# A graph-network layer on one core: c2 added to the node rows by VectorE in the output ring, the last scaling done by ScalarE

## The chip, the core and the metric

The kernel runs on one core of one Trainium2 chip. The core has a matrix engine (TensorE, "PE", with its weight loads shown as "PEld"), a vector engine (VectorE, "DVE"), an activation engine (ScalarE, "ACT"), GpSimd ("POOL"), a synchronising engine that issues DMAs ("SP"), and 16 DMA engines. Each engine works through its own instructions in their order and waits for the others at semaphores. The metric is device time in microseconds, lower is better.

## What is computed

x has 100,000 rows of 128 floats; src and dst are 50,000 edges, sorted by dst. Cut to what matters:

```python
msg = relu(concat(h[src], h[dst], w) @ W1 + b1) @ W2 + b2      # per edge
agg = segment_max(msg, dst);  agg = where(deg > 0, agg, 0)     # per node
upd = relu(concat(h, agg) @ U1 + c1) @ U2 + c2
out = layernorm(h + upd)          # (z - mean) / sqrt(var + 1e-5)
```

The change concerns the last two lines: z = h + relu(...) @ U2 + c2, and its layer norm.

## The kernel before

The work goes in 98 steps. A step has 512 edges and 1024 nodes; the nodes are two halves, b = 0 and b = 1, of four tiles of 128 nodes. Edges run ahead of nodes: in turn t of the loop the edges of step t are worked on and the nodes of step t − 4 (DELAY = 4). `run` writes out the first eight turns, puts turns 8 to 91 in a hardware loop of 21 passes with four turns each, and writes out the last ten, t = 92 to 101. Turns 4 to 97 have edges and nodes together; the last four have nodes only. Every engine has its own `iteration(i, u)`, written by hand, and the order in these functions is the order in which the engine works. There is no scheduler.

PE in one turn: the edges' first layer (`message_hidden`, L601 and L603), the node transposes of half 1 (L595), the node's first layer of half 0 (`node_hidden`, L623 and L626), the edges' second layer (`messages`, L607), the edges' share of the update (`edge_share`, L616), the second node layer of half 0 (`node_updates`, L637 and L639), `node_hidden` of half 1, the transposes of the next edges and nodes (L586, L595), and `node_updates` of half 1. `node_updates` first multiplies a block of ones with c23, three bf16 parts of c2 in three rows (L637, 512 columns), so that c2 stands in PSUM, and then adds hn @ U2 (L639, four tiles). It waits for hn, which ACT writes (`node_relu`, L731).

DVE in one turn: the running maximum over the edges' messages (L968), `residual` of half 0 (z = pZn + xn at L991, four bn_stats at L995, four bn_aggr at L1000), `match` of half 0 of the next nodes (L978, L981), `normalise` of half 0 (reciprocal of the root at L1007, then four tiles (z − mean) × rstd at L1010), `residual` of half 1, `weigh` for the next edges (L959, with the edge weights), `match` of half 1, `normalise` of half 1.

ACT in one turn: the gather indices for later edges (L684), the edges' relu (`edge_relu`, L707), the root of the variance of half 1 of the nodes before (L735), xnT of half 1 (L727), hn of half 0 (L731), `share_rows` (the copy of pAU at L713, a small copy at L715, and the DMA issue at L717), `biased_max` (L722), hn of half 1 (L731), the root of half 0 (L735), and the copies of the next transposes (L702, L703, L727). The names with u or b at the end are ring slots: xn (node rows in) and on (rows out) have R = 4 slots, pZn two PSUM banks.

SP loads xn two steps ahead, loads the windows of the edges' shares (agw), and stores a slot of on when both halves are normalised (norm_ok). At the start it also takes the three bf16 parts of c2 to DRAM and back into c23.

Of the kernel before, what the change touches and what calls it, by code (L numbers as in the profile page):

```python
# [5 lines left out]
P = 128  # L6


def build(nc, x, src, dst, edge_weight, W1, b1, W2, b2, U1, c1, U2, c2, out):
# [36 lines left out]
    with ExitStack() as ctx:  # L46
# [3 lines left out]
        def sem(name):  # L50
            return ctx.enter_context(nc.semaphore(name))

        mask_d = nc.dram_tensor("mask_d", (EP + 1,), bf16).ap()
        ws_d = nc.dram_tensor("ws_d", (EP,), f32).ap()
        part_d = nc.dram_tensor("part_d", (3, D), bf16).ap()
        src_d, dst_d = (nc.dram_tensor(n, (E, 1), i32).ap() for n in ("src_d", "dst_d"))
# [8 lines left out]
        ident = sb("ident", [P, P])  # L65
        row2 = sb("row2", [1, D])
        part2 = sb("part2", [1, 3, D], bf16)
        w1w = sb("w1w", [P, 1])
        c23 = sb("c23", [P, G * D], bf16)
        ones = sb("ones", [P, P], bf16)  # L70

# [66 lines left out]
        std = sb("std", [P, 2, G])  # L138
        rstd = sb("rstd", [P, 2, G])

        late_i = sb("late_i", [P, 1], i32)
# [17 lines left out]
        consts_ok = sem("consts_ok")  # L159
        zeroed = sem("zeroed")  # L160
        ident_ok = sem("ident_ok")
        weights_in = sem("weights_in")
        rows_in = sem("rows_in")
        dst_in = sem("dst_in")
# [5 lines left out]
        scratch_ok = sem("scratch_ok")  # L170
        parts_ok = sem("parts_ok")
        parts_out = sem("parts_out")
        parts_in = sem("parts_in")
        scratch_out = sem("scratch_out")
# [24 lines left out]
        near_ok = sem("near_ok")  # L199
        lm_ok = sem("lm_ok")  # L200
        added = sem("added")
        stat_ok = sem("stat_ok")
        var_ok = sem("var_ok")
        std_ok = sem("std_ok")
        rstd_ok = sem("rstd_ok")
        norm_ok = sem("norm_ok")
        iota_ok = sem("iota_ok")
# [54 lines left out]
        def _(sp):  # L262
# [23 lines left out]

            sp.dma_start(row2[0:1, :], c2.rearrange("(a d) -> a d", a=1)).then_inc(rows_in, 16)
            for t, a in ((w1a, W1[0:D, :]), (w1b, W1[D:2 * D, :]), (w2, W2[:, :]), (u1b, U1[D:2 * D, :]),
                         (u1a, U1[0:D, :]), (u2, U2[:, :])):
                sp.dma_start(t[:, :], a).then_inc(weights_in, 16)  # L290
            for t, a in ((b1c, b1), (b2c, b2), (c1c, c1)):
                sp.dma_start(t[:, :], a.rearrange("(d a) -> d a", a=1)).then_inc(weights_in, 16)
            sp.dma_start(w1w[:, :], W1[2 * D:2 * D + 1, :].rearrange("a d -> d a")).then_inc(weights_in, 16)

# [50 lines left out]
            def store(i, u):  # L345
# [9 lines left out]
                else:  # L355
                    sp.dma_start(out[ds(step * NB, NB), :].rearrange("(b p g) d -> p b g d", b=2, p=P),
                                 on[:, u].rearrange("p (b g) d -> p b g d", b=2)).then_inc(on_out[u], 16)

            sp.wait_ge(zeroed, 1)
            sp.wait_ge(parts_ok, 1)  # L360
            sp.dma_start(part_d.rearrange("(o c) d -> o (c d)", o=1),
                         part2[0:1].rearrange("p c d -> p (c d)")).then_inc(parts_out, 16)
            sp.wait_ge(parts_out, 16)
            sp.dma_start(c23[0:3, :].rearrange("c (g d) -> c g d", g=G),
                         part_d.rearrange("c (a d) -> c a d", a=1).broadcast_to([3, G, D])).then_inc(parts_in, 16)
            sp.wait_ge(scratch_out, 16 * 3)
# [29 lines left out]
        def _(pool):  # L396
            pool.memset(ident[:, :], 0.0).then_inc(ident_ok, 1)
            pool.memset(c23[:, :], 0.0).then_inc(zeroed, 1)
            pool.wait_ge(ident_ok, 1)
# [147 lines left out]
        def _(pe):  # L547
# [84 lines left out]
            def node_updates(i, u, b):  # L632
                n = 2 * (R * i + u) + b
                pe.wait_ge(hn_ok, n + 1)
                if not (isinstance(i, int) and n < 2):
                    pe.wait_ge(added, n - 1)
                nc.tensor.matmul(pZn[b][:, :], ones[:, :], c23[:, :], start=True, stop=False)  # L637
                for j in range(G):
                    last = nc.tensor.matmul(pZn[b][:, j * P:(j + 1) * P], hn[:, b, j * P:(j + 1) * P], u2[:, :],  # L639
                                            start=False, stop=(j == G - 1))  # L640
                last.then_inc(n_z, 1)
# [31 lines left out]
            pe.wait_ge(weights_in, 16 * NW)  # L673
            pe.wait_ge(parts_in, 16)
            run(pe, iteration)
# [3 lines left out]
        def _(act):  # L679
# [53 lines left out]
            def root(i, u, b):  # L733
                act.wait_ge(var_ok, 2 * (R * i + u) + b + 1)
                nc.scalar.activation(std[:, b, :], mv[:, b, :, 1], ACT.Sqrt, bias=eps[:, :]).then_inc(std_ok, 1)  # L735

            def iteration(i, u):
                node, node_next, node_past = at(i, u, -DELAY), at(i, u, 1 - DELAY), at(i, u, -DELAY - 1)
                edge_next, edge_past = at(i, u, 1), at(i, u, -1)
                if real(*at(i, u, R)):  # L740
                    gather_rows(*at(i, u, R))
                if real(i, u):
                    edge_relu(i, u)
                if real(*node_past):
                    root(*node_past, 1)
                if real(*node):
                    node_rows_T(*node, 1)
                    node_relu(*node, 0)
                if real(*edge_past):
                    if isinstance(i, int) and R * i + u == 1:  # L750
                        act.wait_ge(tables_ok, 3)
                    share_rows(*edge_past)
                if real(i, u):
                    biased_max(i, u)
                if real(*node):
                    node_relu(*node, 1)
                    root(*node, 0)
                if real(*edge_next):
                    edge_rows_T(*edge_next)
                if real(*node_next):  # L760
                    node_rows_T(*node_next, 0)

            edge_rows_T(0, 0)
            act.wait_ge(weights_in, 16 * NW)
            run(act, iteration)
            root(*at(0, 0, STEPS - 1), 1)

            act.wait_ge(flag_ok, 2)
# [11 lines left out]
        def _(dve):  # L780
# [23 lines left out]
            nc.vector.memset(tally[:, 1:2], 1.0)  # L804
            nc.vector.memset(mask0[:, :], NEG)
            nc.vector.memset(ones[:, :], 1.0).then_inc(consts_ok, 1)

            def three_parts(parts, rest):

                for a, part in enumerate(parts):  # L810
                    link(nc.vector.tensor_copy(part, rest))
                    if a < 2:
                        link(nc.vector.tensor_tensor(rest, rest, part, ALU.subtract))

# [73 lines left out]
            table(2, ends_t[:, 1, :], pXdH)  # L888
            dve.wait_ge(rows_in, 16)
            three_parts([part2[:, a] for a in range(3)], row2[:, :])  # L890
            dve.nop(nofuse=True)
            dve.sem_inc(parts_ok, 1)

            link(nc.vector.scalar_tensor_tensor(out=ldf[:, :], in0=flat[1], scalar=float(-SKIP), in1=lastf[:, :],
# [77 lines left out]
            def match(i, u, b):  # L972
# [3 lines left out]
                if not (isinstance(i, int) and n < 2):  # L976
# [6 lines left out]
                                        ALU.is_equal).then_inc(lm_ok, 1)  # L983

            def residual(i, u, b):
                z = on[:, u, b * G:(b + 1) * G, :]
                n = 2 * (R * i + u) + b
                dve.wait_ge(n_z, n + 1)
                if b == 0 and reused(i):
                    dve.wait_ge(on_out[u], 16 * i)  # L990
                nc.vector.tensor_tensor(z, pZn[b][:, :].rearrange("p (g d) -> p g d", g=G),  # L991
                                        xn[:, u, b * G:(b + 1) * G, :], ALU.add).then_inc(added, 1)
                dve.wait_ge(added, n + 1)
                for g in range(G):
                    last = nc.vector.bn_stats(stats[:, b, g, :], z[:, g, :])  # L995
                last.then_inc(stat_ok, 1)
                dve.wait_ge(stat_ok, n + 1)
                dve.nop(nofuse=True)
                for g in range(G):
                    last = nc.vector.bn_aggr(mv[:, b, g, :], stats[:, b, g, :])  # L1000
                last.then_inc(var_ok, 1)

            def normalise(i, u, b):
                z = on[:, u, b * G:(b + 1) * G, :]
                n = 2 * (R * i + u) + b
                dve.wait_ge(std_ok, n + 1)
                nc.vector.reciprocal(rstd[:, b, :], std[:, b, :]).then_inc(rstd_ok, 1)  # L1007
                dve.wait_ge(rstd_ok, n + 1)
                for g in range(G):
                    last = nc.vector.tensor_scalar(z[:, g, :], z[:, g, :], mv[:, b, g, 0:1], rstd[:, b, g:g + 1],  # L1010
                                                   ALU.subtract, ALU.mult)
                last.then_inc(norm_ok, 1)

            def iteration(i, u):
# [9 lines left out]
                if real(*node):  # L1024
                    normalise(*node, 0)
                    residual(*node, 1)
                if real(*edge_next):
                    weigh(*edge_next)
                if real(*node_next):
                    match(*node_next, 1)  # L1030
                if real(*node):
                    normalise(*node, 1)

            locate()
            dve.wait_ge(weights_in, 16 * NW)
            weigh(0, 0)
            run(dve, iteration)


# [20 lines left out]
```

## Time and profile before

| | |
|---|---|
| median of 3 runs | 1163.25 us (1161.76 to 1163.85) |
| the profiled execution, time | 1163.21 us |
| the profiled execution, span in the trace | 1161.5 us |
| PE busy | 1097.6 us (94%) |
| DVE busy | 1003.6 us (86%) |
| POOL busy | 766.0 us (66%) |
| ACT busy | 580.3 us (50%) |

The span is from the first instruction to the last one; the time has 1.7 us more around it. Busy shares are means over the whole span, so they don't say which engine is waited for; the chain of waits and the order in time do.

### The profile page before, as it was taken

Reading aid. Unit: us, or ns where it says so; the run is one execution under the profiler, and the core shown is the slowest. Engines: PE = TensorE matmul, PEld = TensorE weight load, DVE = VectorE, ACT = ScalarE, POOL = GpSimd, SP = SyncE. Lnnn points to the kernel's source line nnn. Section 1 sums busy time; section 2 is a strip of 40 time slices with the busy share of each in tenths; the row PEclk is TensorE's granted clock in tenths of the full one; section 3 lists DMA queues with packets and bytes.
Section 4 is the critical chain, followed back from the end, with each engine's and each line's share of the span. In section 5 each row is a group of like instructions: output and inputs, shape, how many; then the busy total and the mean of one; then the engine's idle time right before and its main releaser. Section 6 shows DMA issues by size and latency. Waiting matters only on the chain.

```text
span 1161.5 us, 27882 instructions
## 1 busy us (share of the span) xinstructions
PE 1097.6 (94%) x6730; PEld 839.7 (72%) x6730; DVE 1003.6 (86%) x3410; ACT 580.3 (50%) x1275; POOL 766.0 (66%) x795
## 2 busy tenths in 40 slices
PE   1779999999999999999999999999999999999982
PEld 1457777777777777777777777777777777777762
DVE  5548988989999989999999999998999999999884
ACT  0145555555555555555555555555555555555531
POOL 6777777777777776776776766766766767764000
PEclk9899999999999999999999999999999999999997
DMA  6259988988888888888888888888888888888661
GB/s 177 69 140 258 256 244 263 262 242 264 253 245 262 247 251 257 245 248 259 248 244 251 257 251 249 253 254 245 254 258 239 256 258 244 254 255 241 190 174 58
DMA packets 276445, 272.23 MB, mean 234 GB/s; under 512 B 35325, under 2 KB 201239, under 8 KB 276415
## 3 DMA queue, kind: packets, MB, share of 16 engines
q1 hardware_dynamic: 197469, 194.17, 58.0%
q0 software_dynamic: 25088, 51.43, 15.2%
q10 hardware_dynamic: 53858, 26.29, 8.1%
q8 instruction: 10, 0.16, 0.1%
q14 instruction: 20, 0.16, 0.0%
HBM read 194.28 MB, written 77.48 MB: 234 GB/s over the span
## 4 chain that ended last, share of the span: by engine, by line
PE 91%; DVE 4%; ACT 1%; DMA 1%; issue 1%; POOL 1%; SPq 0%; ACTq 0%; DVEq 0%; POOLq 0%
PE pZn L639 15%; PE pHn L626 14%; PE pHn L623 14%; PE pM L607 8%; PE pAU L616 7%; PE pXdH L601 7%; PE pXdH L603 7%; PE pXn L595 7%; PE pZn L637 4%; PE pXs L586 4%; PE pXdH L586 4%; DVE stats L995 1%; DMA xd<-in_x_dram,gi 1%; DVE on L1010 1%; DVE on L991 1%
## 5 line engine op out<-in xcount | busy, mean ns | idle before, releaser
L440 POOL DMA_INDIRECT xs<-in_x_dram,gi x392 | 387.4, 988 | 177.1 <-issue 113.9
L440 POOL DMA_INDIRECT xd<-in_x_dram,gi x392 | 374.1, 954 | 119.6 <-issue 115.6
L626 PEld LDWEIGHTS pHn<-lm,agw 128*128 128x128 f32 x1568 | 205.9, 192 | 93.7 <-issue 93.7
L1010 DVE TENSOR_SCALAR on<-on,mv,rstd 128x128 f32<-128x128 f32 x784 | 221.0, 363 | 7.1
L639 PEld LDWEIGHTS pZn<-u,hn 128*128 128x128 f32 x1568 | 206.0, 192 | 7.2
L707 ACT ACTIVATE h<-h,b1c 128x512 f32<-128x512 f32 x98 | 70.8, 722 | 278.3 <-DVE h L959 278.3
L626 PE MATMUL pHn<-lm,agw 128*128 128x128 f32 x1568 | 206.6, 275 | 0.0
L639 PE MATMUL pZn<-u,hn 128*128 128x128 f32 x1568 | 206.6, 275 | 0.0
L623 PE MATMUL pHn<-xnT,u1a 128*128 128x512 f32 x392 | 200.6, 594 | 0.0
L991 DVE TENSOR_TENSOR on<-pZn,xn 128x512 f32<-128x512 f32 x196 | 135.1, 689 | 52.6 <-PE pZn L639 41.9
L731 ACT ACTIVATE hn<-pHn,c1c 128x512 f32<-128x512 f32 x196 | 134.8, 688 | 87.0 <-PE pHn L626 83.7
L995 DVE BATCH_NORM_STATS2 stats<-on 128x6 f32<-128x128 f32 x784 | 170.9, 281 | 6.7
L981 DVE TENSOR_TENSOR lm<-node_f,near 128x512 f32<-128x512 f32 x196 | 136.2, 695 | 6.8
L616 PEld LDWEIGHTS pAU<-u1b,aggb 128*128 128x128 f32 x784 | 102.8, 192 | 46.4 <-issue 46.4
L595 PEld LDWEIGHTS pXn<-ident,xn 128*128 128x128 f32 x784 | 94.7, 141 | 49.6 <-issue 49.6
L968 DVE TENSOR_TENSOR_SCAN agg<-mk,agg,pM 128x512 f32<-128x512 bf16 x97 | 123.4, 1272 | 6.3 <-PE pM L607 6.3
L595 PE MATMUL pXn<-ident,xn 128*128 128x128 f32 x784 | 117.6, 273 | 0.0
L727 ACT COPY xnT<-pXn 128x512 f32<-128x512 f32 x196 | 114.3, 583 | 0.0
L607 PE MATMUL pM<-h,w 128*128 128x512 f32 x196 | 104.4, 614 | 7.3 <-ACT h L707 7.3
L601 PE MATMUL pXdH<-xdT,w1b 128*128 128x512 f32 x196 | 101.8, 601 | 5.1 <-ACT xdT L702 5.1
L713 ACT COPY agu<-pAU 128x512 f32<-128x512 f32 x98 | 57.5, 586 | 94.3 <-PE pAU L616 94.3
L616 PE MATMUL pAU<-u1b,aggb 128*128 128x128 f32 x784 | 103.3, 275 | 0.0
(104 smaller groups left out, 1139.9 us busy)
## 6 DMA issues: line engine op xcount, KB each, us to landing
agw<-agu_d SPq DMA_DIRECT2D x784, 64.5 KB
xn<-in_x_dram SPq DMA_DIRECT2D x98, 512.0 KB
out_dram<-on SPq DMA_DIRECT2D x97, 512.0 KB
agu_d<-agu ACTq DMA_DIRECT2D x98, 258.0 KB
wb<-ws_d SPq DMA_DIRECT2D x98, 256.0 KB
mk<-mask_d SPq DMA_DIRECT2D x98, 128.0 KB
xs<-in_x_dram,gi POOLq DMA_INDIRECT x392
xd<-in_x_dram,gi POOLq DMA_INDIRECT x392
```

What stands on the lines that cost most here:

```text
L440: pool.indirect_dma_start(rows[:, u, j, :], None, x[:, :], bass.IndirectOffsetOnAxis(ap=gi[:, u, k, j:j + 1], axis=0)).then_inc(gathered[u ...
L595: last = nc.tensor.transpose(pXn[:, j * P:(j + 1) * P], xn[:, u, b * G + j, :], ident[:, :])
L601: nc.tensor.matmul(pXdH[:, :], w1b[:, :], xdT[:, :], start=True, stop=False)
L607: nc.tensor.matmul(pM[:, :], w2[:, :], h1[:, :], start=True, stop=True).then_inc(e_msg, 1)
L616: last = nc.tensor.matmul(pAU[:, j * P:(j + 1) * P], aggb[:, j * P:(j + 1) * P], u1b[:, :], start=True, stop=True)
L623: nc.tensor.matmul(pHn[:, :], u1a[:, :], xnT[:, b, :], start=True, stop=False)
L626: last = nc.tensor.matmul(pHn[:, :].rearrange("p (g j q) -> p j g q", j=G, q=P // G)[:, j], agw[:, u, b * G + j, 0:D], lm[:, b * G + j, :] ...
L639: last = nc.tensor.matmul(pZn[b][:, j * P:(j + 1) * P], hn[:, b, j * P:(j + 1) * P], u2[:, :], start=False, stop=(j == G - 1))
L981: nc.vector.tensor_tensor(lm[:, b * G:(b + 1) * G, :], node_f[:, b * G:(b + 1) * G, :], near[:, b, :].rearrange("p (g a) -> p g a", a=1).b ...
L991: nc.vector.tensor_tensor(z, pZn[b][:, :].rearrange("p (g d) -> p g d", g=G), xn[:, u, b * G:(b + 1) * G, :], ALU.add).then_inc(added, 1)
L995: last = nc.vector.bn_stats(stats[:, b, g, :], z[:, g, :])
L1010: last = nc.vector.tensor_scalar(z[:, g, :], z[:, g, :], mv[:, b, g, 0:1], rstd[:, b, g:g + 1], ALU.subtract, ALU.mult)
```

## The change

`node_updates` no longer multiplies ones with c23; its four products start the PSUM bank themselves. c2 is loaded once, broadcast to all partitions (c2b, 128 × 128 floats). A new DVE function `shift_rows` writes xn + c2b for all 1024 nodes of a step into the ring slot of on, behind `match` of half 1, one turn ahead of that step's `residual`; `residual` then adds pZn to what stands there. DVE's `normalise` becomes `scales`: the reciprocal, and one small instruction for offset = −mean × rstd. The scaling itself, rstd × z + offset for four tiles, becomes four ACT instructions with two per-partition operands each (`normalise` in ACT's block). For half 0 they stand at the end of ACT's turn; for half 1 they stand in the next turn, between `share_rows` and `biased_max`. The three parts of c2, their DMAs and the constants for them are gone.

```diff
@@ PE: node_updates
-                nc.tensor.matmul(pZn[b][:, :], ones[:, :], c23[:, :], start=True, stop=False)
                 for j in range(G):
                     last = nc.tensor.matmul(pZn[b][:, j * P:(j + 1) * P], hn[:, b, j * P:(j + 1) * P], u2[:, :],
-                                            start=False, stop=(j == G - 1))
+                                            start=True, stop=True)
@@ ACT
+            def normalise(i, u, b):
+                act.wait_ge(offset_ok, 2 * (R * i + u) + b + 1)
+                for g in range(G):
+                    z = on[:, u, b * G + g, :]
+                    last = nc.scalar.activation(z, z, ACT.Identity, bias=offset[:, b, g:g + 1],
+                                                scale=rstd[:, b, g:g + 1])
+                last.then_inc(norm_ok, 1)
...
                     share_rows(*edge_past)
+                if real(*node_past):
+                    normalise(*node_past, 1)
                 if real(i, u):
                     biased_max(i, u)
...
                 if real(*node_next):
                     node_rows_T(*node_next, 0)
+                if real(*node):
+                    normalise(*node, 0)
@@ DVE
+            def shift_rows(i, u):
+
+                dve.wait_ge(xn_in[u], 16 * (i + 1))
+                if reused(i):
+                    dve.wait_ge(on_out[u], 16 * i)
+                nc.vector.tensor_tensor(on[:, u, :, :], xn[:, u, :, :],
+                                        c2b[:, :].rearrange("p (a d) -> p a d", a=1).broadcast_to([P, J, D]), ALU.add
+                                        ).then_inc(shifted, 1)
...
-                if b == 0 and reused(i):
-                    dve.wait_ge(on_out[u], 16 * i)
+                if b == 0:
+                    dve.wait_ge(shifted, R * i + u + 1)
                 nc.vector.tensor_tensor(z, pZn[b][:, :].rearrange("p (g d) -> p g d", g=G),
-                                        xn[:, u, b * G:(b + 1) * G, :], ALU.add).then_inc(added, 1)
+                                        z, ALU.add).then_inc(added, 1)
...
-            def normalise(i, u, b):
-                z = on[:, u, b * G:(b + 1) * G, :]
+            def scales(i, u, b):
+
                 n = 2 * (R * i + u) + b
                 dve.wait_ge(std_ok, n + 1)
                 nc.vector.reciprocal(rstd[:, b, :], std[:, b, :]).then_inc(rstd_ok, 1)
                 dve.wait_ge(rstd_ok, n + 1)
-                for g in range(G):
-                    last = nc.vector.tensor_scalar(z[:, g, :], z[:, g, :], mv[:, b, g, 0:1], rstd[:, b, g:g + 1],
-                                                   ALU.subtract, ALU.mult)
-                last.then_inc(norm_ok, 1)
+                nc.vector.scalar_tensor_tensor(out=offset[:, b, :], in0=mv[:, b, :, 0], scalar=-1.0,
+                                               in1=rstd[:, b, :], op0=ALU.mult, op1=ALU.mult).then_inc(offset_ok, 1)
...
                 if real(*node_next):
                     match(*node_next, 1)
+                    shift_rows(*node_next)
                 if real(*node):
-                    normalise(*node, 1)
+                    scales(*node, 1)
```

Where this puts the new instructions is seen best on two engines, in a turn inside the hardware loop. On ACT, before, from the copy of pAU (L713) to the root of half 0 (names in brackets are the semaphores waited for):

```order
L713 COPY agu<-pAU 128x4x128 [waits agu_out2,e_au]
L715 ISA
L715 COPY agu<-ld_t 128x4
L717 ISA [waits agu_ok]
L717 DMA agu_d<-agu 128x4x129
L722 ACTIVATE aggb<-agg,b2c 128x512 [waits agg_ok]
L731 ACTIVATE hn<-pHn,c1c 128x512 [waits n_h]
L735 ACTIVATE std<-mv,eps 128x4 [waits var_ok]
```

On ACT now, the same stretch; line numbers are those of the changed kernel, where L698, L707, L716 and L720 are the old L713, L722, L731 and L735:

```order
L698 COPY agu<-pAU 128x4x128 [waits agu_out2,e_au]
L700 ISA
L700 COPY agu<-ld_t 128x4
L702 ISA [waits agu_ok]
L702 DMA agu_d<-agu 128x4x129
L726 ACTIVATE on<-on,offset,rstd 128x128 [waits offset_ok]
L726 ACTIVATE on<-on,offset,rstd 128x128 x3
L707 ACTIVATE aggb<-agg,b2c 128x512 [waits agg_ok]
L716 ACTIVATE hn<-pHn,c1c 128x512 [waits n_h]
L720 ACTIVATE std<-mv,eps 128x4 [waits var_ok]
```

Four instructions of 128 × 128 now stand between the DMA issue and the two activations that follow it, the second of which writes hn of half 1. On DVE, before, from `weigh` to the running maximum of the next turn:

```order
L959 SCALAR_TENSOR_TENSOR h<-wb,w1w,pXdH 128x512 [waits h1_ok,e_h1]
L978 TENSOR_SCALAR near<-agw,base_f 128x4 [waits n_h,win_in1_1]
L980 REGISTER_ALU
L981 TENSOR_TENSOR lm<-node_f,near 128x512 [waits near_ok]
L1007 RECIPROCAL rstd<-std 128x4 [waits std_ok]
L1010 TENSOR_SCALAR on<-on,mv,rstd 128x128 [waits rstd_ok]
L1010 TENSOR_SCALAR on<-on,mv,rstd 128x128 x3
L968 SCALAR_TENSOR_TENSOR agg<-mk,agg,pM 128x512 [waits agg_ok,e_msg]
```

On DVE now, the same stretch:

```order
L944 SCALAR_TENSOR_TENSOR h<-wb,w1w,pXdH 128x512 [waits h1_ok,e_h1]
L963 TENSOR_SCALAR near<-agw,base_f 128x4 [waits n_h,win_in1_1]
L965 REGISTER_ALU
L966 TENSOR_TENSOR lm<-node_f,near 128x512 [waits near_ok]
L972 REGISTER_ALU
L974 REGISTER_ALU [waits xn_in1]
L975 TENSOR_TENSOR on<-xn,c2b 128x1024 [waits on_out1]
L1001 RECIPROCAL rstd<-std 128x4 [waits std_ok]
L1003 SCALAR_TENSOR_TENSOR offset<-mv,rstd 128x4 [waits rstd_ok]
L953 SCALAR_TENSOR_TENSOR agg<-mk,agg,pM 128x512 [waits agg_ok,e_msg]
```

The four scalings have left this stretch; the addition of 1024 columns, with its waits for the loaded rows and the free ring slot, and the small offset have come in.

## Rows read from the trace of the kernel before

**Rows 1.** Page, busy time: engine, busy us, share of the span, instructions.

```profile
PE 1097.6 (94%) x6730; PEld 839.7 (72%) x6730; DVE 1003.6 (86%) x3410; ACT 580.3 (50%) x1275; POOL 766.0 (66%) x795
```

**Rows 2.** Chain in order of time, first turns: start us, us, what.

```profile
61.20 0.73 ACT h L707
...
61.97 1.13 PE pM L607 x2
...
64.02 0.59 ACT agu L713
...
65.16 0.72 ACT aggb L722
...
80.41 0.22 PE pZn L637
```

**Rows 3.** The same chain, last common turn and node-only turns.

```profile
1095.19 0.22 PE pZn L637
1095.40 0.89 PE pZn L639 x8
...
1100.20 0.86 PE pM L607 x2
...
1101.95 0.21 PE pZn L637
...
1111.09 0.91 PE pZn L639 x8
...
1120.01 0.91 PE pZn L639 x8
```

**Rows 4.** Order in time on ACT, one loop turn; brackets: idle before, releaser.

```profile
605.01 0.72 ACT L707 ACTIVATE h<-h,b1c 128x512 f32<-128x512 f32 x1 [2.76 <-DVE h L959]
605.64 0.28 ACT L735 ACTIVATE std<-mv,eps 128x4 f32<-128x4 f32 x1
...
607.92 0.59 ACT L713 COPY agu<-pAU 128x512 f32<-128x512 f32 x1 [0.94 <-PE pAU L616]
...
608.77 0.41 ACTq L717 DMA_DIRECT2D agu_d<-agu  x1
609.23 0.72 ACT L722 ACTIVATE aggb<-agg,b2c 128x512 f32<-128x512 f32 x1 [0.63 <-ACT agu L715]
610.70 0.69 ACT L731 ACTIVATE hn<-pHn,c1c 128x512 f32<-128x512 f32 x1 [0.75 <-PE pHn L626]
```

**Rows 5.** Order in time on DVE, the same turn.

```profile
602.18 0.68 DVE L991 TENSOR_TENSOR on<-pZn,xn 128x512 f32<-128x512 f32 x1
...
604.23 0.75 DVE L959 SCALAR_TENSOR_TENSOR h<-wb,w1w,pXdH 128x512 f32<-128x512 f32 x1
...
605.95 0.18 DVE L1007 RECIPROCAL rstd<-std 128x4 f32<-128x4 f32 x1
606.17 1.12 DVE L1010 TENSOR_SCALAR on<-on,mv,rstd 128x128 f32<-128x128 f32 x4
607.20 1.27 DVE L968 TENSOR_TENSOR_SCAN agg<-mk,agg,pM 128x512 f32<-128x512 bf16 x1
609.04 0.69 DVE L991 TENSOR_TENSOR on<-pZn,xn 128x512 f32<-128x512 f32 x1 [0.57 <-PE pZn L639]
```

**Rows 6.** Groups by line and form: busy us, mean ns of one | idle before.

```profile
L981 DVE TENSOR_TENSOR lm<-node_f,near 128x512 f32<-128x512 f32 x196 | 136.2, 695 | 6.8
...
L707 ACT ACTIVATE h<-h,b1c 128x512 f32<-128x512 f32 x98 | 70.8, 722 | 278.3 <-DVE h L959 278.3
...
L713 ACT COPY agu<-pAU 128x512 f32<-128x512 f32 x98 | 57.5, 586 | 94.3 <-PE pAU L616 94.3
...
L735 ACT ACTIVATE std<-mv,eps 128x4 f32<-128x4 f32 x196 | 55.8, 285 | 15.7 <-DVE mv L1000 15.7
...
L715 ACT COPY agu<-ld_t 128x4 f32 x84 | 16.9, 201 | 0.0
...
L904 DVE TENSOR_TENSOR thr_i<-thr_i,shift 128x128 int32<-128x128 int32 x1 | 0.3, 291 | 0.0
```

More of the change, by code:

```diff
@@ L54, in build @@
         ws_d = nc.dram_tensor("ws_d", (EP,), f32).ap()
-        part_d = nc.dram_tensor("part_d", (3, D), bf16).ap()
         src_d, dst_d = (nc.dram_tensor(n, (E, 1), i32).ap() for n in ("src_d", "dst_d"))
@@ L65, in build @@
         ident = sb("ident", [P, P])
-        row2 = sb("row2", [1, D])
-        part2 = sb("part2", [1, 3, D], bf16)
         w1w = sb("w1w", [P, 1])
-        c23 = sb("c23", [P, G * D], bf16)
-        ones = sb("ones", [P, P], bf16)
+        c2b = sb("c2b", [P, D])
         ints = sb("ints", [P, 3, CH, P], i32)
@@ L139, in build @@
         rstd = sb("rstd", [P, 2, G])
+        offset = sb("offset", [P, 2, G])
         late_i = sb("late_i", [P, 1], i32)
@@ L159, in build @@
         consts_ok = sem("consts_ok")
-        zeroed = sem("zeroed")
         ident_ok = sem("ident_ok")
         weights_in = sem("weights_in")
-        rows_in = sem("rows_in")
+        c2_in = sem("c2_in")
         dst_in = sem("dst_in")
@@ L170, in build @@
         scratch_ok = sem("scratch_ok")
-        parts_ok = sem("parts_ok")
-        parts_out = sem("parts_out")
-        parts_in = sem("parts_in")
         scratch_out = sem("scratch_out")
@@ L200, in build @@
         lm_ok = sem("lm_ok")
+        shifted = sem("shifted")
         added = sem("added")
@@ L205, in build @@
         rstd_ok = sem("rstd_ok")
+        offset_ok = sem("offset_ok")
         norm_ok = sem("norm_ok")
@@ L285, in _ @@
             load_edges(src, dst, edge_weight.bitcast(i32), dst_in, src_in, edge_weight_in)
-            sp.dma_start(row2[0:1, :], c2.rearrange("(a d) -> a d", a=1)).then_inc(rows_in, 16)
             for t, a in ((w1a, W1[0:D, :]), (w1b, W1[D:2 * D, :]), (w2, W2[:, :]), (u1b, U1[D:2 * D, :]),
@@ L292, in _ @@
                 sp.dma_start(t[:, :], a.rearrange("(d a) -> d a", a=1)).then_inc(weights_in, 16)
+            sp.dma_start(c2b[:, :], c2.rearrange("(a d) -> a d", a=1).broadcast_to([P, D])).then_inc(c2_in, 16)
             sp.dma_start(w1w[:, :], W1[2 * D:2 * D + 1, :].rearrange("a d -> d a")).then_inc(weights_in, 16)
@@ L357, in store @@
                                  on[:, u].rearrange("p (b g) d -> p b g d", b=2)).then_inc(on_out[u], 16)
[L359 to L365, printed above, removed]
             sp.wait_ge(scratch_out, 16 * 3)
@@ L397, in _ @@
             pool.memset(ident[:, :], 0.0).then_inc(ident_ok, 1)
-            pool.memset(c23[:, :], 0.0).then_inc(zeroed, 1)
             pool.wait_ge(ident_ok, 1)
@@ L673, in _ @@
             pe.wait_ge(weights_in, 16 * NW)
-            pe.wait_ge(parts_in, 16)
             run(pe, iteration)
@@ L766, in _ @@
             root(*at(0, 0, STEPS - 1), 1)
+            normalise(*at(0, 0, STEPS - 1), 1)
             act.wait_ge(flag_ok, 2)
@@ L804, in _ @@
             nc.vector.memset(tally[:, 1:2], 1.0)
[L805 to L813, printed above, removed]
+            nc.vector.memset(mask0[:, :], NEG).then_inc(consts_ok, 1)
             dve.wait_ge(dst_in, 16 * 6)
@@ L888, in _ @@
             table(2, ends_t[:, 1, :], pXdH)
[L889 to L892, printed above, removed]
             link(nc.vector.scalar_tensor_tensor(out=ldf[:, :], in0=flat[1], scalar=float(-SKIP), in1=lastf[:, :],
@@ L1024, in iteration @@
                 if real(*node):
-                    normalise(*node, 0)
+                    scales(*node, 0)
                     residual(*node, 1)
@@ L1030, in iteration @@
                     match(*node_next, 1)
+                    shift_rows(*node_next)
                 if real(*node):
-                    normalise(*node, 1)
+                    scales(*node, 1)
             locate()
             dve.wait_ge(weights_in, 16 * NW)
+            dve.wait_ge(c2_in, 16)
             weigh(0, 0)
```

## The prediction, made before the changed kernel ran

> **What bounds the kernel now.** I read the busy shares first: PE 94%, DVE 86%, ACT 50% [rows 1]. That makes PE the suspect, no more. The chain of waits settles it. Between L637 of half 0 in turn 4, at 80.41 us [rows 2], and the same line in turn 97, at 1101.95 [rows 3], the chain stays on PE from product to product, so 93 turns take (1101.95 − 80.41) / 93 = **10.98 us** each, all of it PE work. Before and behind that stretch it runs through several engines: about 80 us of edges alone, and 60 us of nodes alone. So what the change is worth is settled in the 93 turns: what it takes from PE there counts in full, until another loop of waits is longer than what is left of PE's.
>
> Such a loop is already close. ACT has gaps, but they stand in front of particular instructions: in one turn it waits 0.94 us for pAU before L713 and 0.75 us for pHn before L731 of half 1 [rows 4]. The second gap is all the room between `share_rows` and hn of half 1, and hn of half 1 is what PE's last product of the turn waits for.
>
> **Part 1: PE loses L637.** Each costs the chain 0.21 to 0.22 us [rows 3], two a turn: 0.43 us. If PE remained the bound, a turn would take 10.98 − 0.43 = 10.55 us. The weight load of hn, so far behind L637, would come behind the last transpose; both lie beside running products.
>
> **Part 2: DVE.** A turn loses eight scalings, two groups of 1.12 us [rows 5], and gains two small offsets and one addition of 1024 columns. The addition is not in the trace; the nearest row is L981, two float operands from SBUF, 512 columns, 695 ns [rows 6]. Twice that, 1.39 us, is the upper end. The same kind of addition of 128 columns takes 291 [rows 6], so 384 columns cost 404 ns, and 512 more than L981 cost 539: 1.23 us, which I take as 1.24. The offset has 4 columns; the reciprocal of the same size takes 0.18 [rows 5], and I take 0.2. Per turn: −2.24 + 1.24 + 0.4, so about −0.6: DVE's load falls. But the place matters: the stretch from L1007 of half 1 to the running maximum is 607.20 − 605.95 = 1.25 us now [rows 5] and becomes about 1.24 + 0.2 + 0.2 = 1.64. The maximum, and what stands behind it, comes 0.4 us later. What hides it: DVE then waits 0.57 us for PE before L991 [rows 5]. If PE's product were that much earlier (0.21 from its lost L637), 0.36 would be left, so it is a near fit, and a loss of a few hundredths is possible. The waits of `shift_rows` (rows loaded, slot stored) I cost at nothing: the same rows are read at about that time by PE's transposes of half 0, and the store of the slot was issued more than a turn before; behind them on DVE are the half-1 scales, the maximum and the residual. If that cover failed, they would all shift.
>
> **Part 3: ACT gains eight instructions a turn.** Four stand behind the last copy of the turn, for half 0. ACT next has to deliver h at L707, before which it waits 2.76 us for DVE [rows 4]; 1.5 us fit. The gather indices that ACT writes in this gap for POOL come later by the same 1.5 us; POOL works 66% of the span [rows 1] and gathers three turns ahead, so this is a shift. SP's store of a slot waits for ACT instead of DVE, about 3 us later in the turn; SP has the next loads of its turn gated by a DMA of the shares anyway, so I cost it at nothing.
>
> The other four, for half 1, stand between the DMA issue (L717) and L722, and L731 of half 1 is behind both. What one costs: an activation with one per-partition operand takes 285 ns at 4 columns and 722 at 512 [rows 6], so about 285 + 124 × 0.86 = 392 at 128. The second operand's price is not in the trace. From below it is zero. The nearest pair of rows, with and without an operand at 4 columns, gives 285 − 201 = 84 ns; the pair at 512 columns 722 − 586 = 136 (another source memory), the upper end [rows 6]. I take 84, since in size the new instruction is nearer to 4 columns than to 512: 476 ns. Neighbours overlap: L735 starts 0.63 us after L707, which takes 0.72 [rows 4], so 0.09 of each is hidden, and one start follows the other after **0.385 us** (0.30 to 0.44). Four: **1.54 us** (1.20 to 1.73).
>
> The Trainium skill, "ScalarE: Activation LUTs", section "What ACT_TABLE_LOAD costs", prices each per-partition operand at 93 ns and the overlap at as much. By it four would take an estimated 4 × 386 ns = 1.54 us, the same sum. The same page, under "Rules for kernel authors", would leave additions and products to VectorE. Here DVE does its four in 1.12 us [rows 5] against the 1.54 above, and by that rule the move itself would be the loss, which is what the next paragraph arrives at from rows.
>
> Now the loop, from one L713 to the next, in the new order: L713 to the slot behind the DMA issue, 609.23 − 607.92 = 1.31 [rows 4]; four scalings 1.54; L722 until L731 may start, 0.63, as L707 to L735 [rows 4]; L731 itself 0.69 [rows 4]; PE starting again behind ACT, 0.04 + 0.27 = 0.31 (L607 in an early turn starts 0.04 behind the end of h, and takes 1.13 where it takes 0.86 in the steady stream [rows 2, 3]); from the start of L639 to that of L607, 1100.20 − 1095.40 = 4.80 [rows 3]; L607 0.86, then L616 as long as L639, 0.89, and a hand-over of 0.04 to L713. Sum: 1.31 + 1.54 + 0.63 + 0.69 + 0.31 + 4.80 + 0.86 + 0.93 = **11.07 us**. The way through DVE is as long: L639 0.93 with the hand-over, L991 to L959 2.05, L959 to L707 0.78 [rows 4, 5], L707 to L713 2.82 where nothing else is late [rows 2], in place of the last three terms: 11.06. So the bound moves from PE (10.55 left) to a loop through ACT, PE and DVE, 0.09 longer than the turn of now. PE gives back the 0.43 it saved, as a wait before L639 of half 1.
>
> **Sum.** The 84 turns in the hardware loop: 84 × 0.09 = +7.3. In turns that are written out, L713 to L722 is 65.16 − 64.02 = 1.14 [rows 2] instead of 1.31, so 10.90 a turn: nine of them, −0.7. Node-only turns take 1120.01 − 1111.09 = 8.92 [rows 3], with one group of scalings of 1.12 us in their chain; it leaves, but the residual behind it then waits for PE's second product: I take 0.4 a turn for five turns, −2. The last half is scaled by ACT (about 1.54 + 0.1) with an offset before it, instead of 1.12: +0.7. The start loses a trip of c2 through DRAM that isn't in the chain: 0. Together +5.3, so 1163.2 + 5.3, about **1168 us** on the profiled execution's own time, which is also the median's.
>
> **Rivals.** *The second operand is free.* Then four scalings take 4 × 0.30 = 1.20, a loop turn 10.73, a written-out one 10.56: 84 × −0.25 + 9 × −0.42 − 1.3 = −26, 1137 us: faster, through the same loop. For it: no row shows such an operand; against it: the one-operand price of 84 ns. The point from which it decides: below 0.36 us a start the change is a gain. *PE stays the bound.* If the scalings of half 1 fall into time that ACT loses anyway (for example, beside the 0.41 us DMA issue), a turn is 10.55: 93 × −0.43 − 1.3 = −41, 1122 us. Against it: L717 stands on ACT's own sequencer ahead of them, and ACT works in order. *The dearer operand* (136 ns): four take 1.73, a turn 11.26: 84 × 0.28 + 9 × 0.11 − 1.3 = +23, 1186 us. *DVE too late:* if the addition were 1.39 and the maximum 0.55 later, the residual of half 0 would start about 0.2 later, which the variance of half 0 passes to ACT's root with 0.9 us to spare; it costs nothing alone, only together with a further delay, and I count it with the dearer operand.
>
> **How the numbers follow.** The forecast has 0.6: its loop is nine terms from rows, each good to a few hundredths, together perhaps 0.08 a turn, or 7 us, so from 1157 to 1180. The free operand has 0.13, PE as the bound 0.08, the dear operand and anything else that lengthens the loop 0.19. What a measurement of this kernel can tell from no change is about 0.2%, 2.3 us. Of the forecast's 0.6 I give 0.11 to faster, 0.13 to same and 0.36 to slower. Faster: 0.11 + 0.13 + 0.08 = 0.32; same 0.13; slower 0.36 + 0.19 = 0.55. The range takes in both prices of the operand, 1137 to 1186, and leaves out PE as the bound and worse mishaps; the forecast's own part is 1157 to 1180.
>
> **What would show it.** In the profile of the changed kernel: no L637 on PE; a wait of about 0.5 us before L639 of half 1, released by hn; starts of ACT's scalings 0.385 us apart; L722 about 2.85 us behind L713 instead of 1.31; ACT without a wait before L731 of half 1; the chain no longer PE alone but ACT, PE and DVE in turn; 11.07 us a loop turn. The prediction is wrong if PE's stream is unbroken (then the turn is near 10.55), if the scalings are closer together than 0.36 us, or if DVE waits for a store or load in `shift_rows`.

## The result, and the profile after

The changed kernel takes **1173.3 us** (1172.2 to 1175.0, 4 runs) against 1162.6 us for the kernel before on the same chip: the ratio is 1.0092, with a 95% interval of 1.0075 to 1.011. It is slower, as forecast, and inside the range; the forecast of 1168 us was low by 5 us, so the loss of 10.7 us is about twice the 5 that were forecast.

The page of the changed kernel, busy time (as [rows 1]) and the chain's shares by engine and by line; the last line is the chain's shares by engine in the kernel before:

```profile
PE 1079.7 (92%) x6534; PEld 807.9 (69%) x6534; DVE 934.0 (80%) x2914; ACT 860.7 (74%) x2059; POOL 805.0 (69%) x794
...
PE 58%; ACT 25%; issue 7%; ACTq 4%; DVE 2%; DMA 1%; POOL 1%; SPq 0%; POOLq 0%; DVEq 0%
ACT on L726 13%; PE pZn L625 10%; PE pM L594 8%; PE pAU L603 8%; PE pHn L613 7%; PE pXdH L588 7%; PE pHn L610 7%; PE pXdH L590 7%; ACT hn L716 5%; ACTq L702 4%; PE pXn L582 4%; ACT aggb L707 3%; ACT agu L700 2%; ACT agu L698 1%; DMA xd<-in_x_dram,gi 1%
...
PE 91%; DVE 4%; ACT 1%; DMA 1%; issue 1%; POOL 1%; SPq 0%; ACTq 0%; DVEq 0%; POOLq 0%
```

PE is less busy by 17.9 us and DVE by 69.6, yet the span is longer by 9.1 (1170.6 against 1161.5). What tells where it went is the chain: ACT has 25% of it, and its new line L726 alone 13%, where PE had 91% of the chain before. Here is one loop turn of that chain in order of time (start us, us, what), and the same ACT line four turns on:

```profile
590.16 0.05 ACT agu L698
...
601.18 0.05 ACT agu L698
...
602.03 0.39 ACTq L702
...
602.46 1.65 ACT on L726 x4
604.11 0.61 ACT aggb L707
604.72 0.58 ACT hn L716
...
605.35 1.16 PE pZn L625 x8
...
610.41 0.99 PE pM L594 x2
611.41 0.91 PE pAU L603 x8
...
612.41 0.07 ACT agu L698
...
634.59 0.05 ACT agu L698
```

Read it as a circle: PE's share product (L603) lets ACT copy (L698) and issue a DMA (L702); the four scalings (L726), aggb (L707) and hn of half 1 (L716) follow in ACT's order; only then can PE start its last product (L625), and from there PE works through to the next L603. Four such turns take 634.59 − 590.16 = 44.43 us, 11.11 each. The order in time shows the same turn from ACT's, PE's and DVE's side:

```profile
602.46 1.65 ACT L726 ACTIVATE on<-on,offset,rstd 128x128 f32<-128x128 f32 x4 [0.60 <-issue]
...
604.02 0.71 ACT L707 ACTIVATE aggb<-agg,b2c 128x512 f32<-128x512 f32 x1
...
604.63 0.67 ACT L716 ACTIVATE hn<-pHn,c1c 128x512 f32<-128x512 f32 x1
...
605.35 1.16 PE L625 MATMUL pZn<-u,hn 128*128 128x128 f32 x8 [0.25 <-ACT hn L716]
...
609.51 0.72 ACT L692 ACTIVATE h<-h,b1c 128x512 f32<-128x512 f32 x1 [0.95 <-DVE h L944]
...
610.26 1.22 DVE L975 TENSOR_TENSOR on<-xn,c2b 128x1024 f32<-128x1024 f32 x1
```

L716 stands without a bracket: ACT's 0.75 us of room before hn of half 1 [rows 4] is gone, and the wait has moved to PE, in front of L625. PE loses there 0.25 us of idle time and 1.16 − 0.89 = 0.27 us in the product itself, which takes 0.89 in an unbroken stream; together 0.52. The groups show the same over the whole run (busy us, mean ns of one | idle before, releaser):

```profile
L726 ACT ACTIVATE on<-on,offset,rstd 128x128 f32<-128x128 f32 x784 | 323.8, 488 | 61.5 <-ACT agu L700 38.5
...
L716 ACT ACTIVATE hn<-pHn,c1c 128x512 f32<-128x512 f32 x196 | 132.8, 678 | 2.6 <-PE pHn L613 2.6
```

Where the 9.1 us lie: the common turns ran from 80.41 to 1101.95 [rows 2, 3]; now the corresponding points are the ends of L603 in turns 4 and 97:

```profile
79.00 0.89 PE pAU L603 x8
79.90 0.89 PE pZn L625 x8
...
1110.55 0.91 PE pAU L603 x8
1111.47 0.59 ACT agu L698
```

From 79.90 to 1111.46 there are 1031.6 us instead of 1021.5: the 93 turns cost 10.0 more. The start gives back 0.5 (79.90 instead of 80.41) and the end 0.4 (1170.6 − 1111.46 = 59.1, before 1161.5 − 1101.95 = 59.55).

### The profile page after: what moved, and what is told of

It reads as the page before. It is cut to its first block, busy times and chain, and to the rows that moved or that the text cites. A ratio compares the mean times of both kernels' runs of the same rounds, so it can differ in the third digit from the quotient of the medians.

```text
span 1170.6 us, 27913 instructions
## 1 busy us (share of the span) xinstructions
PE 1079.7 (92%) x6534; PEld 807.9 (69%) x6534; DVE 934.0 (80%) x2914; ACT 860.7 (74%) x2059; POOL 805.0 (69%) x794
## 4 chain that ended last, share of the span: by engine, by line
PE 58%; ACT 25%; issue 7%; ACTq 4%; DVE 2%; DMA 1%; POOL 1%; SPq 0%; POOLq 0%; DVEq 0%
ACT on L726 13%; PE pZn L625 10%; PE pM L594 8%; PE pAU L603 8%; PE pHn L613 7%; PE pXdH L588 7%; PE pHn L610 7%; PE pXdH L590 7%; ACT hn L716 5%; ACTq L702 4%; PE pXn L582 4%; ACT aggb L707 3%; ACT agu L700 2%; ACT agu L698 1%; DMA xd<-in_x_dram,gi 1%
## 5 line engine op out<-in xcount | busy, mean ns | idle before, releaser
L427 POOL DMA_INDIRECT xs<-in_x_dram,gi x392 | 414.7, 1058 | 149.8 <-issue 117.3
L427 POOL DMA_INDIRECT xd<-in_x_dram,gi x392 | 386.4, 986 | 119.5 <-issue 113.7
L726 ACT ACTIVATE on<-on,offset,rstd 128x128 f32<-128x128 f32 x784 | 323.8, 488 | 61.5 <-ACT agu L700 38.5
L625 PE MATMUL pZn<-u,hn 128*128 128x128 f32 x1568 | 217.4, 282 | 34.6 <-ACT hn L716 33.8
L625 PEld LDWEIGHTS pZn<-u,hn 128*128 128x128 f32 x1568 | 190.2, 191 | 58.4 <-ACT hn L716 58.4
L985 DVE TENSOR_TENSOR on<-pZn,on 128x512 f32<-128x512 f32 x196 | 135.1, 689 | 93.7 <-PE pZn L625 92.9
L603 PEld LDWEIGHTS pAU<-u1b,aggb 128*128 128x128 f32 x784 | 102.8, 192 | 46.4 <-issue 46.4
L716 ACT ACTIVATE hn<-pHn,c1c 128x512 f32<-128x512 f32 x196 | 132.8, 678 | 2.6 <-PE pHn L613 2.6
L698 ACT COPY agu<-pAU 128x512 f32<-128x512 f32 x98 | 57.5, 586 | 93.9 <-PE pAU L603 93.9
L975 DVE TENSOR_TENSOR on<-xn,c2b 128x1024 f32<-128x1024 f32 x98 | 119.5, 1219 | 0.0
L594 PE MATMUL pM<-h,w 128*128 128x512 f32 x196 | 103.2, 608 | 7.4 <-ACT h L692 7.3
(100 smaller groups left out, 1172.9 us busy)
```

The costliest lines, as they stand in the source:

```text
L427: pool.indirect_dma_start(rows[:, u, j, :], None, x[:, :], bass.IndirectOffsetOnAxis(ap=gi[:, u, k, j:j + 1], axis=0)).then_inc(gathered[u ...
L594: nc.tensor.matmul(pM[:, :], w2[:, :], h1[:, :], start=True, stop=True).then_inc(e_msg, 1)
L603: last = nc.tensor.matmul(pAU[:, j * P:(j + 1) * P], aggb[:, j * P:(j + 1) * P], u1b[:, :], start=True, stop=True)
L716: nc.scalar.activation(hn[:, b, :], pHn[:, :], ACT.Relu, bias=c1c[:, :]).then_inc(hn_ok, 1)
L726: last = nc.scalar.activation(z, z, ACT.Identity, bias=offset[:, b, g:g + 1], scale=rstd[:, b, g:g + 1])
```

## The experiments

The theory: what counts is the place of the four scalings of half 1 inside the circle above, not ACT's load. The rivals: ACT's added load as such; the offsets coming late from DVE behind `shift_rows`; and, from the prediction, the price of the second operand and PE as the bound. All edits are made to the changed kernel unless said otherwise. "A loop turn" below is the distance between the starts of ACT's copy of pAU, 80 turns apart, divided by 80; by that measure it is 10.99 us before and 11.12 after.

**no_half1.** Without ACT's scalings of half 1; that half of the output stays unscaled.

```diff
                 act.wait_ge(offset_ok, 2 * (R * i + u) + b + 1)
+                if b == 1:
+                    act.nop(nofuse=True)
+                    act.sem_inc(norm_ok, 1)
+                    return
                 for g in range(G):
```

> The changed kernel without ACT's four scalings of half 1 (that half of the output is left unscaled; ACT only waits for the offset and counts the half as done). Theory, the loop through ACT: the four scalings are 1.56 us of a loop turn of 11.12 us; without them the loop is about 9.6, less than PE's own 10.55, so PE's stream closes up: 93 turns of 10.55, about 1121 us. Rival, ACT's load as such (eight more instructions a turn, wherever they stand): half of the added work is gone, a turn of about 10.84, about 1147 us.

Measured: 1121.2 us (before 1163.1; ratio 0.9636, 0.962 to 0.9652), a loop turn 10.55. The chain is PE's again:

```profile
PE 91%; DVE 2%; DMA 2%; ACT 1%; issue 1%; SPq 1%; POOL 1%; ACTq 0%; POOLq 0%; DVEq 0%
```

Half of ACT's new work was taken out: the whole loss went, and all that PE could gain, 0.43 us a turn, came. Load as such would have given 1147.

**no_half0.** The same with `b == 0`: the other half of ACT's new work.

> The changed kernel without ACT's four scalings of half 0, which stand at the end of ACT's turn (that half of the output is left unscaled). Theory, the loop through ACT: they fill a wait of ACT that stays 0.9 us long, so nothing moves: 1173 us within 3, and ACT's wait before the edges' relu grows from 0.85 to about 2.4 us. Rival, ACT's load as such: about 1147 us, as without half 1.

Measured: 1173.3 us (ratio 1.0082, 1.006 to 1.0103), a loop turn 11.12: nothing moved. In the order in time on ACT the wait before the edges' relu grew instead, from 0.95 to

```profile
609.09 0.72 ACT L692 ACTIVATE h<-h,b1c 128x512 f32<-128x512 f32 x1 [2.49 <-DVE h L948]
```

So four instructions of the same form cost 52 us in one place of ACT's order and nothing in the other. ACT's load as the cause falls.

**three.** One of the four scalings of half 1 fewer; one tile of eight stays unscaled.

```diff
-                for g in range(G):
+                for g in range(G - b):
```

> The changed kernel with three of the four tiles of half 1 scaled (one tile of eight in the output is left unscaled). Theory, the loop through ACT: one start, 0.39 us, less in every turn, so 10.73 in the loop and 10.55, PE's own, outside it: 1173 - 84 x 0.39 - 9 x 0.35, about 1137 us. Rival, ACT's load: an eighth of what the change adds, about 1167 us.

Measured: 1136.6 us (ratio 0.977, 0.9753 to 0.9786), a loop turn 10.74. One instruction, 0.38 us of a turn (11.12 − 10.74), 36.7 us of the kernel (1173.3 − 1136.6): each start in the circle counts in full until PE's own 10.55 is reached. The page puts 87% of this run's chain on PE all the same:

```profile
PE 87%; SPq 3%; DVE 2%; ACT 2%; DMA 2%; issue 2%; POOL 1%; ACTq 0%; POOLq 0%; DVEq 0%
...
L625 PE MATMUL pZn<-u,hn 128*128 128x128 f32 x1568 | 217.6, 282 | 7.9 <-ACT hn L716 7.9
...
L625 PEld LDWEIGHTS pZn<-u,hn 128*128 128x128 f32 x1568 | 191.1, 192 | 23.2 <-ACT hn L716 18.3
```

PE still waits for hn, but the wait now lies in front of the weight loads (23.2 us over the run, against 10.1 in no_half1) and in the length of the products (217.6 against 208.3), which the chain counts as PE's work. So the turn of 10.74, and not the chain's share, tells that the circle is still the longer one.

**one_operand.** The constant 1.0 as scale for half 1, so one per-partition operand instead of two; half 1 is shifted but not scaled.

```diff
-                                                scale=rstd[:, b, g:g + 1])
+                                                scale=1.0 if b else rstd[:, b, g:g + 1])
```

> The changed kernel with the constant 1.0 in place of the per-partition scale in the four scalings of half 1 (that half of the output is shifted but not scaled). Theory: the second operand costs about 0.09 us an instruction, four times in the loop: a start every 0.30 instead of 0.39, a turn of 11.12 - 0.36 = 10.76, about 1141 us. If the operand is free, or is hidden by the start of the next: 1173 us.

Measured: 1138.6 us (ratio 0.9787, 0.9771 to 0.9803), a loop turn 10.75. The scalings of half 1 stand alone in two kernels' groups: with two operands in no_half0 (its L730), with one in this kernel:

```profile
L730 ACT ACTIVATE on<-on,offset,rstd 128x128 f32<-128x128 f32 x392 | 161.5, 482 | 61.0 <-ACT agu L700 33.8
...
L726 ACT ACTIVATE on<-on,offset 128x128 f32<-128x128 f32 x392 | 125.3, 390 | 60.4 <-issue 38.8 <-ACT agu L700 17.1 <-DVE offset L1003 4.6
```

The second operand costs 482 − 390 = 92 ns an instruction in this place, as the turn says too ((11.12 − 10.75) / 4 = 0.09 us), and 35 us of the kernel. The forecast had taken 84 ns for it and 392 for the instruction with one.

**offset_first.** On DVE the scales of half 1 ahead of `shift_rows`.

```diff
                 if real(*node_next):
                     match(*node_next, 1)
-                    shift_rows(*node_next)
                 if real(*node):
                     scales(*node, 1)
+                if real(*node_next):
+                    shift_rows(*node_next)
```

> The changed kernel with DVE's scales of half 1 ahead of shift_rows instead of behind it, so that ACT's operands for half 1 are there 1.2 us earlier; nothing else. Theory, the loop through ACT: the scalings wait for ACT's own DMA issue, not for the offset, so 1173 us within 3. Rival, the offset comes late because of shift_rows: up to 1.2 us a turn less, PE's own 10.55, about 1121 us.

Measured: 1173.4 us (before 1161.8; ratio 1.01, 1.0078 to 1.0122), a loop turn 11.12. With the offset earlier nothing moved, so it was not what the scalings waited for; that rival falls.

**split.** The same DVE order, and two of the four scalings of half 1 moved ahead of the copy of pAU. Nothing is left out.

```diff
...
+                if real(*node_past):
+                    normalise(*node_past, 1, range(0, 2))
                 if real(*edge_past):
...
                     share_rows(*edge_past)
                 if real(*node_past):
-                    normalise(*node_past, 1)
+                    normalise(*node_past, 1, range(2, G))
...
```

> The same order on DVE, and on ACT two of the four scalings of half 1 ahead of the copy of pAU, where ACT waits 0.93 us for PE, and two behind the DMA issue; nothing is left out. Theory, the loop through ACT: two starts, 0.78 us, leave the loop, 11.12 - 0.78 = 10.34, less than PE's 10.55: 1173 - 93 x 0.56, about 1121 us, up to 1130 where loop turns lose a few hundredths elsewhere; faster than both kernels. Rival, ACT's load as such: all eight are still there, 1173 us.

Measured: **1121.4 us** (ratio 0.9661, 0.9638 to 0.9683), a loop turn 10.55. ACT's busy time is that of the changed kernel, as the page's busy line shows (865.3 against 860.7 us); only the order is different. On ACT, one turn:

```profile
561.59 0.87 ACT L727 ACTIVATE on<-on,offset,rstd 128x128 f32<-128x128 f32 x2
562.61 0.59 ACT L698 COPY agu<-pAU 128x512 f32<-128x512 f32 x1 [0.16 <-PE pAU L603]
...
563.89 0.88 ACT L727 ACTIVATE on<-on,offset,rstd 128x128 f32<-128x128 f32 x2 [0.60 <-ACT agu L700]
...
565.29 0.67 ACT L716 ACTIVATE hn<-pHn,c1c 128x512 f32<-128x512 f32 x1
...
PE 1051.2 (94%) x6534; PEld 803.2 (72%) x6534; DVE 942.1 (84%) x2914; ACT 865.3 (77%) x2059; POOL 797.7 (71%) x794
```

Two scalings fill ACT's wait for pAU, of which 0.16 us is left; hn is written in time, and PE has 91% of the chain again. This beats both kernels: by 3.4% the one before, and by 4.4% the changed one, whose DVE order alone (offset_first) made no difference.

**dve_half1.** Half 1 scaled by DVE as before the change, half 0 by ACT.

```diff
...
+                if b == 1:
+                    z = on[:, u, b * G:(b + 1) * G, :]
+                    for g in range(G):
+                        last = nc.vector.tensor_scalar(z[:, g, :], z[:, g, :], mv[:, b, g, 0:1], rstd[:, b, g:g + 1],
+                                                       ALU.subtract, ALU.mult)
+                    last.then_inc(norm_ok, 1)
+                    return
```

> The changed kernel with half 1 scaled by DVE as before the change, half 0 by ACT. Theory: the loop through ACT is gone (9.6 us); DVE has its 10.41 us of before less a group of 1.12 plus 1.2 for shift_rows and 0.2 for the offset, about 10.65, so DVE and PE (10.55) bound together: about 1130 to 1135 us. Rival, the running maximum too late behind shift_rows and the scaling: DVE on the chain with 10.9 or more, 1160 us or slower.

Measured: 1121.1 us (ratio 0.9653, 0.9632 to 0.9673), a loop turn 10.55, PE's own, with PE on 90% of the chain: better than expected. The next run gives a likely reason.

**c2_only.** c2 by `shift_rows`, no product on PE, all scaling by DVE as before (the last edit with `if True:` and no scaling on ACT).

> Only the first half of the change: c2 by shift_rows on DVE, no product for it on PE, all scaling by DVE as before. Theory: PE has 10.55, but DVE gets 1.2 us on top of 10.41, about 11.6 a turn, and becomes the bound: about 1217 us. Rival, DVE's waits for PE take it up: 1121 us.

Measured: 1191.8 us (ratio 1.0262, 1.0242 to 1.0283), a loop turn 11.28. DVE is the bound, as expected, but 25 us less than expected. The chain by engine, and one turn on DVE, from the residual of half 1 to that of half 1 in the next turn:

```profile
DVE 74%; issue 18%; PE 3%; ACT 1%; DVEq 1%; DMA 1%; POOL 1%; SPq 0%; ACTq 0%; POOLq 0%
```

```profile
602.25 0.68 DVE L980 TENSOR_TENSOR on<-pZn,on 128x512 f32<-128x512 f32 x1
...
605.85 1.22 DVE L970 TENSOR_TENSOR on<-xn,c2b 128x1024 f32<-128x1024 f32 x1
606.99 0.17 DVE L996 RECIPROCAL rstd<-std 128x4 f32<-128x4 f32 x1
...
613.60 0.68 DVE L980 TENSOR_TENSOR on<-pZn,on 128x512 f32<-128x512 f32 x1
```

With DVE as the bound, 11.28 us a turn are the old work and the addition, which takes 606.99 − 605.85 = 1.14 of it (start to start). That puts the old work at an estimated 10.14 us, not the 10.41 that "a turn less the wait before L991" had given: 0.27 us a turn more of the kernel before was waiting than was shown as idle time. For dve_half1 the estimate is 10.14 − 1.12 + 1.14 + 0.2 = 10.36, under PE's 10.55, which agrees with its running at PE's pace.

**scale_only.** The other half of the change alone, made to the kernel before: all scaling by ACT at the same places, c2 still by the product on PE.

```diff
...
+                if real(*node_past):
+                    normalise(*node_past, 1)
                 if real(i, u):
                     biased_max(i, u)
...
-                    normalise(*node, 0)
+                    scales(*node, 0)
...
```

> Only the second half of the change: all scaling by ACT, c2 still by the bf16 product on PE, no shift_rows on DVE. Theory, the loop through ACT: the product stands in the loop only where PE starts again behind hn of half 1, where it adds about 0.15 us (1.35 from the end of hn to the end of the last product in the node-only turns of the kernel before, 1.20 now), so a loop turn of 11.12 + 0.15 = 11.27 and about 1163 + 84 x 0.29 - 1, 1185 us: the lost product is worth 0.15 of its 0.43 us. Rival: it is worth all 0.43, a turn of 11.55, about 1210 us; or nothing, since PE has the wait anyway, 1173 us.

Measured: 1184.1 us (before 1162.7; ratio 1.0189, 1.0165 to 1.0212), a loop turn 11.24. Beside the whole change, which drops the product and adds `shift_rows`, that is 11.24 − 11.12 = 0.12 us a turn. The chain shows where each of the two products of c2 stands (the first takes 0.22 in the stream, the second 0.39 behind ACT):

```profile
606.17 0.22 PE pZn L639
...
610.38 0.39 PE pZn L639
610.77 0.89 PE pZn L641 x8
```

Behind hn of half 1, PE needs 0.39 + 0.89 = 1.28 us here where the changed kernel needs 1.16 (L625): that is the 0.12 of a turn, and nothing is left over for `shift_rows` or for the product ahead of half 0.

**store_late.** SP's store of a slot one turn later, for the end of the kernel.

```diff
-                nxt, ahead, done = at(i, u, 1 - DELAY), at(i, u, 2 - DELAY), at(i, u, -DELAY - 1)
+                nxt, ahead, done = at(i, u, 1 - DELAY), at(i, u, 2 - DELAY), at(i, u, -DELAY - 2)
```

> The changed kernel with SP's store of a slot one turn later. Expected if SP's wait for ACT ahead of the store is what delays the last window loads: the chain near the end no longer passes through SP's loads, about 1 us less at the end, nothing in the common turns (11.12 a loop turn). If not: the same piece of SP and DMA stands in the chain.

Measured: 1172.9 us in one run. The piece still stands in the chain near the end:

```profile
1138.28 1.60 SPq L337
...
1143.56 2.08 DMA agw<-agu_d
```

So SP's wait for ACT ahead of the store is not the cause. What brings SP into the last two turns is taken up below.

## Why the prediction was right, and where its sizes were off

**Right in mechanism.** The bound moved from PE's stream to the circle through ACT, PE and DVE, and PE's 0.43 us came back as a wait in front of the last product, released by hn: 0.52 us in the turn shown, about 0.5 forecast. no_half1, no_half0, three and split each show it from another side: out of the place, PE's 10.55 us a turn comes out, which is the rival "PE stays the bound" made true (1121 against its 1122). Forecast terms beside what the turn above shows: L698 to the first scaling 1.31, measured 602.46 − 601.18 = 1.28; four scalings 1.54, measured 604.02 − 602.46 = 1.56; L707 to L716 0.63, measured 0.61; hn 0.69, measured 0.67; PE's restart with its product 0.31 + 0.89, measured 0.04 + 1.16, the same 1.20.

The Trainium skill, "ScalarE: Activation LUTs", section "What ACT_TABLE_LOAD costs", gives an estimated 479 ns for the new instruction (186 plus two operands of 93 plus 128 columns at 0.833), and 386 with one operand. The trace agrees: 488 over both halves, 482 in half 1, and 390 with one operand. The rule of the same page of the Trainium skill, under "Rules for kernel authors", leaves additions and products to VectorE per element. For one group of four the trace agrees (1.12 us on DVE, 1.56 on ACT); for the whole kernel it did not decide: with c2 added on DVE, all scaling on DVE took 1191.8 us, half of it on ACT or all of it there in a better order 1121.

**A thin margin.** The sign hung on 0.09 us a turn (11.07 against 10.98), about as much as the 0.08 that the prediction allowed for its own sum; so that the change came out slower and not the same was less sure than the mechanism, and the chances said so.

**Off in size: a loop turn, 11.12 instead of 11.07.** The 93 turns cost 10.0 us more where the sum had 7.3 − 0.7 = 6.6, most of what the forecast missed. The written-out turns kept to their 10.90 (10.88 to 10.94 in the last five common turns); the loop's did not. The sum has one value for each step, and the four turns of a pass differ: the turn before the one shown above takes 601.18 − 590.16 = 11.02 us, the one shown 11.23. In the chain the shorter one has the forecast's terms, 0.86 for L594 and 601.18 − 600.25 = 0.93 from L603 to L698; the one shown has 0.99 and 1.00. The shorter one's rows:

```profile
599.39 0.86 PE pM L594 x2
600.25 0.91 PE pAU L603 x8
```

In the turn shown the way through DVE is the later one: L594 starts at 610.28, 0.05 behind the end of h. Its two mis-sized terms are L991 to L959, forecast 2.05, now 608.73 − 606.54 = 2.19 from L985 to L944, and L707 to L713, forecast 2.82, now 612.41 − 609.51 = 2.90. The 2.82 came from a turn with edges alone [rows 2]; the loop turn in the prediction's own rows has 607.92 − 605.01 = 2.91 [rows 4].

**Off in size: the end.** Forecast −1.3 us with the last scalings, measured −0.4. The node-only turns did get shorter by the expected 0.4 or 0.5; in the chain one of them is the distance of two restarts of PE:

```profile
1115.53 1.17 PE pZn L625 x8
...
1123.94 1.17 PE pZn L625 x8
...
1138.65 2.77 DMA agw<-agu_d
```

8.41 us (1123.94 − 1115.53) instead of 8.92 [rows 3]. But behind them a stretch of SP's window loads and their DMA entered the chain. The prediction had costed SP at nothing; store_late shows that the store, which it had in mind, is not the reason. The order in time on SP shows more. Its last two groups of window loads start at 1116.72 and 1126.73 in the kernel before (L342), and at 1127.04 and 1137.06 now (L337). From group to group SP takes 10.0 us in both kernels, longer than a node-only turn of either; the shorter turns overtake it, and part of their gain goes into waiting for the last windows. Why SP takes so long there (one load of the windows' indices lasts 2.4 us in both, against a median of 0.30) had no run.

**Right, and now measured:** the addition of 1024 columns takes 1.22 us (1.24 forecast), the offset 0.16 to 0.17 (0.2). The waits of `shift_rows` cost nothing: L975 has no idle time before it. The rival with a free second operand was a true description of another kernel: 1137 expected for it, 1138.6 measured in one_operand. What had no run is the cause of the variation between the four turns of a loop pass (11.02 to 11.26). It does not come from the change: the kernel before has it too (10.86 to 11.13), and so has split (10.43 to 10.73).

## What to carry to other kernels

An engine that is busy half of the time has no free half: its gaps stand in front of particular instructions, and new work costs nothing in one gap and its full length in another. Before moving work to such an engine, write the circle that goes through it, from one instruction back to the same one, with start-to-start distances, and compare its length with the bound's; here a gap of 0.75 us received 1.56. When the circle is too long, move some of the work to the engine's other waits before giving the idea up: the same eight instructions gave +0.9% in one order and −3.4% in the other.

## What the runs showed that I had not expected

The two products of c2 cost 0.43 us a turn while PE was the bound, and 0.12 in scale_only, where the circle is: the one ahead of half 0 falls into the time that PE loses later anyway, and only the one behind ACT's hn counts. And an engine's slack read as "the turn less its shown wait" was too small for DVE: 0.57 us was shown, an estimated 0.84 us was there (10.98 − 10.14). In dve_half1 it is the same: PE sets the pace there, and DVE's residual (its L982) has only 2.7 us of idle time before it in the whole run. That a late operand can lie inside what counts as running on from one instruction to the next would explain it, but no run shows it.
